# Weights, parameters and input laid out on the host and loaded by SyncE, channels first, in a kernel of feed-forward, attention and feed-forward

**Trace summary.** One profiled execution on the slowest core, in us unless ns is written; L12 is line 12 of the kernel. 1 busy time (PEld: TensorE's weight loads), 2 busy tenths in 40 slices (PEclk: granted clock), 3 DMA queues, 4 the chain that ended last, 5 costly groups with the idle time before them and its releaser, 6 DMA issues. The chain is left out here.

```text
span 594.1 us, 10971 instructions; the slowest of 8 cores (582.2 to 594.1 us)
## 1 busy us (share of the span) xinstructions
PE 455.8 (77%) x4280; PEld 288.7 (49%) x4280; DVE 402.6 (68%) x610; ACT 348.4 (59%) x570; POOL 188.2 (32%) x137
## 2 busy tenths in 40 slices
PE   5057899999999887525039999999966898888875
PEld 2045677777777665301013333433233676666654
DVE  3066888988888874758029989886027688768852
ACT  3035586877887867400016676676834477676763
POOL 9004885666665700420000000000002655145400
PEclk9658899999999999858559999999979799998996
DMA  7244001001001000121110000000001010010000
GB/s 184 13 114 122 19 21 36 10 20 35 22 19 29 19 1 2 55 85 81 79 45 1 2 2 1 1 0 2 1 2 36 19 29 19 12 26 19 11 5 19
DMA packets 13737, 18.08 MB, mean 30 GB/s; under 512 B 3868, under 2 KB 9158, under 8 KB 13470
## 3 DMA queue, kind: packets, MB, share of 16 engines
q1 hardware_dynamic: 13350, 17.33, 10.5%
q0 software_dynamic: 336, 0.04, 0.6%
HBM read 9.41 MB, written 1.61 MB: 19 GB/s over the span
## 5 line engine op out<-in xcount | busy, mean ns | idle before, releaser
L1645 ACT ACTIVATE att_probs<-psum 128x512 f32<-128x512 f32 (+1 forms) x128 | 83.2, 702 | 91.0 <-PE psum L1597 90.8
L1663 DVE TENSOR_REDUCE att_neg_half<-psum 128x1 f32<-128x512 f32 x160 | 102.5, 685 | 43.7 <-PE psum L1579 42.7
L660 POOL TENSOR_TENSOR f_h_low<-xs,f_h_high 64x256 fp32r<-64x256 f32 x16 | 11.3, 703 | 228.1 <-ACT f_h_high L933 227.6
L1597 PE MATMUL psum<-Q,K 128*128 128x256 bf16 (+1 forms) x256 | 47.4, 305 | 28.8 <-DMA Q<-att_m_rows 28.2
L678 POOL TENSOR_TENSOR f_rot<-f_rot 128x1024 f32<-128x1024 f32 x24 | 57.0, 2375 | 35.9 <-DVE f_rot L1088 35.3
L1579 PE MATMUL psum<-K,Q 128*128 128x512 bf16 x160 | 56.2, 410 | 15.6 <-DMA Q<-q_parts 13.7
L707 PE MATMUL psum<-wqkv_high,f_h_high 128*128 128x512 f32 x72 | 36.8, 510 | 30.6 <-DVE f_h_low L660 23.1
L688 POOL TENSOR_TENSOR f_rot<-f_rot,f_rnorm 128x512 f32<-128x512 f32 x48 | 51.6, 1095 | 24.0 <-ACT f_rnorm L961 21.7
L670 POOL TENSOR_TENSOR f_rot<-f_rot,f_inverse 128x1024 f32<-128x1024 f32 x21 | 39.8, 1896 | 43.2 <-DVE f_inverse L1119 43.2
L1597 PEld LDWEIGHTS psum<-Q,K 128*128 128x128 bf16 x256 | 22.6, 99 | 53.0 <-issue 30.6
L1607 PE MATMUL psum<-att_probs,vq 128*9 128x256 f32 (+1 forms) x512 | 46.9, 438 | 0.5 <-ACT att_probs L1645 0.5
(11 more groups left out here) (175 smaller groups left out, 1146.6 us busy)
## 6 DMA issues: line engine op xcount, KB each, us to landing
f_v_mix<-f_v_cur SPq DMA_DIRECT2D x48, 128.0 KB, 2.3
K<-k_parts SPq DMA_DIRECT2D x3, 576.0 KB
late_base<-in_rot SPq DMA_DIRECT2D x1, 1024.0 KB, 11.0
su_wqkv<-in_L_ffn_wqkv SPq DMA_DIRECT2D x1, 768.0 KB, 7.9
late_wqkv<-in_L_ffn_wqkv SPq DMA_DIRECT2D x1, 768.0 KB, 6.5
k_parts<-prj_parts_k SPq DMA_DIRECT2D x3, 256.0 KB, 2.0
late_w<-in_L_ffn_w SPq DMA_DIRECT2D x2, 341.0 KB
Q<-q_parts SPq DMA_DIRECT2D x1, 648.0 KB
```

The costliest lines, as they stand in the source:

```text
L1597: last = nc.tensor.matmul(e_slot(e)[:, h % 2, 0:columns(qc)], K[:, head(j, h), kt * P:(kt + 1) * P], Q[qc][:, head(j, h), :], start=True, ...
L1645: nc.scalar.activation(probs[:, g % 2, 2 * e:2 * e + 2, 0:columns(qc)], e_slot(e)[:, :, 0:columns(qc)], ACT.Exp, scale=float(DH) ** -0.5). ...
L1663: last = nc.vector.tensor_reduce(neg_half[:, j, row, kc:kc + 1], bank[:, :], AX.X, ALU.max, negate=True)
```

**Timings so far.**

| what | value |
| --- | --- |
| time, median of 3 executions | 591.79 us (590.46 to 592.6) |
| the profiled execution, its own time | 595.91 us |
| its span on the slowest core (core 5) | 594.1 us |
| spans of the eight cores | 582.2 to 594.1 us |
| core 7, the fastest: span, first instruction of feed-forward | 582.2 us, at 23.28 us |
| core 5: first instruction of feed-forward | at 31.69 us |
| busy on core 5 | PE 455.8, VectorE 402.6, ScalarE 348.4, GpSimd 188.2 us |
| DMA in the first 17 us of core 5 | 164 GB/s |
| SyncE, core 5: the second pair of small table loads | issued at 6.58 us, 5.39 us for two |
| SyncE, core 5: loads of late weights | issued from 31.66 to 47.22 us |
| first weights' conversion on ScalarE | starts at 10.10 us |

**Task.**

```python
def layer(x, ...):                       # one feed-forward layer, two of them in a row
    h = shift_token(x)                   # upper half of the channels from the token before
    q, k, v = split(h @ wqkv)
    q, k = rotary_xpos(l2norm(q) * q_scale, l2norm(k) * k_scale)
    x = x + local_attention(q, k, v) @ wo        # windows of 64 tokens and the 64 before
    h = shift_token(x)
    h = (h - mean(h)) / sqrt(var(h) + 1e-5) * ln_g + ln_b
    a, g = split(h @ w1 + b1)
    return x + (a * gelu(g)) @ w2 + b2

def attention(x):                        # 16 heads of 8; weights replaced by mean(|W|) * sign(W)
    q, k, v = binlinear(x, Wq, bq), binlinear(x, Wk, bk), binlinear(x, Wv, bv)
    return binlinear(softmax(q @ k.T * 8 ** -0.5) @ v, Wp, bp)

x = x + 0.5 * ffn(layernorm(x))          # x: 4 sequences x 1024 tokens x 128 channels, float32
x = x + attention(layernorm(x))
x = x + 0.5 * ffn(layernorm(x))
```

**Modification.** The host now lays out the input and the output with channels first, and every weight as it lies in the core's memory, padding included. The small parameters of all kinds lie side by side in one array, the centring matrix in one of its own. SyncE issues all loads, the late weights too, in the set-up stage, thirteen of 5.6 MB together; GpSimd issues none and clears no weight tiles. In set-up the transposes and their evictions are gone, the split of the first weights is shared by GpSimd (a third) and VectorE (two thirds), and GpSimd makes the bf16 identity and mask. In the last stage the transposes back and their copies are gone, and the result is stored as it lies.

```diff
+def small_parameters(inputs, half):
+
+
+    s = np.zeros((P, S_END), np.float32)
+    scales = np.empty((2, LAYERS, 2, FD), np.float32)
+    for q, name in enumerate(("L0_ffn_q_scale", "L0_ffn_k_scale")):
+        rows = np.asarray(inputs[name])
+        scales[0, :, q] = rows
+        scales[1, :, q, 0:FD // 2], scales[1, :, q, FD // 2:] = rows[:, FD // 2:], rows[:, 0:FD // 2]
+    s[:, S_SCALES:S_BV] = scales.reshape(1, -1)
+    s[:, S_BV:S_LN_G] = np.asarray(inputs["L0_attn_bv"])[None]
+    for at, name in ((S_LN_G, "L0_ffn_ln_g"), (S_LN_B, "L0_ffn_ln_b"), (S_B2, "L0_ffn_b2")):
+        s[:, at:at + LAYERS] = np.asarray(inputs[name]).T
+    b1 = np.zeros((LAYERS, 2, CH * HC), np.float32)
+    b1[:, :, 0:HID] = np.asarray(inputs["L0_ffn_b1"]).reshape(LAYERS, 2, HID)
+    s[0:HC, S_B1:S_ATT] = b1.reshape(LAYERS * 2 * CH, HC).T
+    for i, name in enumerate(("L0_attn_bq", "L0_attn_bk")):
+        s[:, S_ATT + i] = np.asarray(inputs[name]).reshape(H, DH).T.reshape(-1)
+    s[:, S_ATT + 2] = np.asarray(inputs["L0_attn_bp"])
+    s[:, S_SEL + half] = 1.0
+    return s
+
+
+def laid_out_weights(inputs):
+
+
+    w1 = np.zeros((P, LAYERS, 2, CH * HC), np.float32)
+    w1[:, :, :, 0:HID] = np.asarray(inputs["L0_ffn_w1"]).reshape(LAYERS, C, 2, HID).transpose(1, 0, 2, 3)
+    w2 = np.zeros((LAYERS, CH * HC, C), np.float32)
+    w2[:, 0:HID] = np.asarray(inputs["L0_ffn_w2"])
+    w2_rows = np.zeros((P, LAYERS, CH, C), np.float32)
+    w2_rows[0:HC] = w2.reshape(LAYERS, CH, HC, C).transpose(2, 0, 1, 3)
+    wo = np.asarray(inputs["L0_ffn_wo"]).reshape(LAYERS, 4, P, C).transpose(2, 0, 1, 3)
+    att = np.stack([np.asarray(inputs["L0_attn_" + name]) for name in ("Wq", "Wk", "Wv", "Wp")], axis=1)
+    wqkv = np.asarray(inputs["L0_ffn_wqkv"])
+    made = dict(w1=w1.reshape(P, LAYERS, W1), w2=w2_rows, wo=wo, att=att, wqkv0=wqkv[0], wqkv1=wqkv[1])
+    return {name: np.ascontiguousarray(w) for name, w in made.items()}
 
 
...
@@ -229,28 +278,17 @@
     def load(self, sp, a):
         m = self.m
 
-        for l in range(LAYERS):
-            sp.dma_start(self.w1[:, l, :].rearrange("p (g n) -> p g n", g=2)[:, :, 0:HID],
-                         a["L0_ffn_w1"][l].rearrange("p (g n) -> p g n", g=2)).then_inc(m.w_in, 16)
-            for k, count, n in W2_CHUNKS:
-                sp.dma_start(m.w2[0:n, l, k:k + count, :],
-                             a["L0_ffn_w2"][l, k * HC:k * HC + count * n, :].rearrange("(k p) c -> p k c", k=count)).then_inc(m.w_in, 16)
-            sp.dma_start(m.wo[:, l, :, :], a["L0_ffn_wo"][l].rearrange("(k p) c -> p k c", p=P)).then_inc(m.w_in, 16)
-        sp.dma_start(self.wqkv[:, :], a["L0_ffn_wqkv"][1]).then_inc(m.qkv_in[1], 16)
-        for i, name in enumerate(("Wq", "Wk", "Wv", "Wp")):
-            sp.dma_start(m.att_raw[:, i, :], a["L0_attn_" + name]).then_inc(m.aw_in, 16)
-
-        for i, name in enumerate(("L0_attn_bq", "L0_attn_bk")):
-            sp.dma_start(m.att_bias[:, i:i + 1], a[name].rearrange("(h d a) -> d h a", d=DH, a=1)).then_inc(m.att_in, 16)
-        sp.dma_start(m.att_bias[:, 2:3], a["L0_attn_bp"].rearrange("(p a) -> p a", a=1)).then_inc(m.att_in, 16)
-        sp.dma_start(m.bv_row[:, :], a["L0_attn_bv"].rearrange("(a n) -> a n", a=1).broadcast_to([P, C])).then_inc(m.att_in, 16)
-        sp.dma_start(m.sel[:, :], a["sel"]).then_inc(m.att_in, 16)
+        sp.dma_start(self.w1[:, :, :], a["w1"]).then_inc(m.w_in, 16)
+        sp.dma_start(m.wo[:, :, :, :], a["wo"]).then_inc(m.w_in, 16)
+        sp.dma_start(m.w2[:, :, :, :], a["w2"]).then_inc(m.w_in, 16)
+        sp.dma_start(self.wqkv[:, :], a["wqkv1"]).then_inc(m.qkv_in[1], 16)
+        sp.dma_start(m.att_raw[:, :, :], a["att"]).then_inc(m.aw_in, 16)
 
     def tensor(self, pe, step):
         if step == 2:
 
-            pe.wait_ge(self.m.w_in, 16 * LAYERS * (2 + len(W2_CHUNKS)))
-            pe.wait_ge(self.m.small_in, 16 * (3 + CH))
+            pe.wait_ge(self.m.w_in, 16 * 3)
+            pe.wait_ge(self.m.small_in, 16)
             for l in range(LAYERS):
                 for k in range(2 * CH):
                     i = l * 2 * CH + k
...
@@ -276,7 +314,8 @@
     def first_tables(self, dve):
 
 
-        dve.wait_ge(self.m.t_in, 16 * (1 + 2 * (1 + 2)))
+        dve.wait_ge(self.m.t_in, 16)
+        dve.wait_ge(self.m.small_in, 16)
         for k in range(2):
             last = self.tables(0, k)
         last.then_inc(self.tabled, 1)
...
@@ -391,91 +430,65 @@
             return semaphore(nc, m, ctx, name)
 
         N = T // 512
-        x_rows = sb("su_x_rows", [P, NT, C])
         consts = sb("su_consts", [P, C_END])
         wqkv = sb("su_wqkv", [P, 3 * INNER])
-        zeroed, ones, c_in, ready, x_tr, x_ev, high, low = (
-            sem(f"su_{n}") for n in ("zeroed", "ones", "c_in", "ready", "x_tr", "x_ev", "high", "low"))
+        ones, c_in, centre_in, high, low = (sem(f"su_{n}") for n in ("ones", "c_in", "centre_in", "high", "low"))
         x_in = [sem(f"su_x_in{n}") for n in range(N)]
         norm = LayerNorm(nc, m, ctx, "ln0", lambda n: m.X[:, n * 512:(n + 1) * 512], dst, [512] * N)
-        ctx.enter_context(nc.allow_non_contiguous_dma(reason="a few columns of parameters"))
         block = ctx.enter_context(nc.Block())
 
         @block.sync
         def _(sp):
+            sp.dma_start(m.centre[:, :], a["centre"]).then_inc(centre_in, 16)
+            for n in range(N):
+                at = slice(n * 512, (n + 1) * 512)
+                sp.dma_start(m.X[:, at], a["x_t"][:, at]).then_inc(x_in[n], 16)
+            sp.dma_start(wqkv[:, :], a["wqkv0"]).then_inc(m.qkv_in[0], 16)
+            sp.dma_start(late.base[:, :, :, :, :], a["rot"].rearrange("a p t q d -> p a t q d")).then_inc(m.t_in, 16)
+            sp.dma_start(m.small[:, :], a["small"]).then_inc(m.small_in, 16)
             sp.dma_start(consts[:, :], a["consts"]).then_inc(c_in, 16)
-            for n in range(N):
-                sp.dma_start(x_rows[:, 4 * n:4 * n + 4, :],
-                             a["L0_attn_x"][n * 512:(n + 1) * 512, :].rearrange("(t p) c -> p t c", p=P)).then_inc(x_in[n], 16)
-            sp.dma_start(wqkv[:, :], a["L0_ffn_wqkv"][0]).then_inc(m.qkv_in[0], 16)
-
-            sp.dma_start(late.base[:, :, :, :, :], a["rot"].rearrange("a p t q d -> p a t q d")).then_inc(m.t_in, 16)
-            for q, name in enumerate(("L0_ffn_q_scale", "L0_ffn_k_scale")):
-                rows = a[name].rearrange("(a l) d -> a l d", a=1)
-                sp.dma_start(late.scales[:, 0, :, q, :], rows.broadcast_to([P, LAYERS, FD])).then_inc(m.t_in, 16)
-                for h in range(2):
-                    o = 32 * h
-                    sp.dma_start(late.scales[:, 1, :, q, 32 - o:64 - o],
-                                 rows[:, :, o:o + 32].broadcast_to([P, LAYERS, 32])).then_inc(m.t_in, 16)
+            sp.dma_start(m.ident[:, :], a["consts"][:, C_ID:C_ID + P]).then_inc(c_in, 16)
+            late.load(sp, a)
 
         @block.gpsimd
         def _(pool):
             nc.gpsimd.memset(m.mean_ones[:, :], 1.0 / C)
             nc.gpsimd.memset(m.least[:, 0:1], -1e-24)
             nc.gpsimd.memset(m.least[:, 1:2], 1e-24)
-            nc.gpsimd.memset(m.eps[:, :], 1e-5).then_inc(ones, 1)
-            nc.gpsimd.memset(late.w1[:, :, :], 0.0)
-            nc.gpsimd.memset(m.w2[:, :, :, :], 0.0)
-            nc.gpsimd.memset(late.b1_raw[:, :, :], 0.0)
-            nc.gpsimd.memset(m.xs[:, :, 0:1], 0.0).then_inc(zeroed, 1)
-            pool.wait_ge(zeroed, 1)
-            pool.dma_start(late.ln_b[:, :], a["L0_ffn_ln_b"].rearrange("l p -> p l")).then_inc(m.small_in, 16)
-            pool.dma_start(late.ln_g[:, :], a["L0_ffn_ln_g"].rearrange("l p -> p l")).then_inc(m.small_in, 16)
-            pool.dma_start(m.b2_all[:, :], a["L0_ffn_b2"].rearrange("l p -> p l")).then_inc(m.small_in, 16)
-            for k in range(CH):
-                n = min(HC, HID - k * HC)
-                pool.dma_start(late.b1_raw[0:n, :, k::CH],
-                               a["L0_ffn_b1"].rearrange("l (g n) -> n l g", g=2)[k * HC:k * HC + n, :, :]).then_inc(m.small_in, 16)
-
+            nc.gpsimd.memset(m.eps[:, :], 1e-5)
+            nc.gpsimd.memset(m.xs[:, :, 0:1], 0.0).then_inc(ones, 1)
             pool.wait_ge(high, 1)
-            nc.gpsimd.tensor_tensor(m.wqkv_low[:, 0, :], wqkv[:, :], m.wqkv_high[:, 0, :].bitcast(FP32),
+            nc.gpsimd.tensor_tensor(m.wqkv_low[:, 0, 0:INNER], wqkv[:, 0:INNER], m.wqkv_high[:, 0, 0:INNER].bitcast(FP32),
                                     ALU.subtract).then_inc(low, 1)
+            pool.wait_ge(c_in, 16 * 2)
+            nc.gpsimd.tensor_copy(m.ident_b[:, :], consts[:, C_ID:C_ID + P])
+            nc.gpsimd.tensor_copy(m.mask[:, :, :], consts[:, C_MASK:].rearrange("p (a n) -> p a n", a=2))
 
         @block.scalar
         def _(act):
             nc.scalar.preload_act_table_set("natural_log_exp_and_others")
-            act.wait_ge(m.qkv_in[0], 16)
```

(110 more changed lines are left out.)

3 lines of the change are left out of this document (removed).

**After the run.** The edit saved 1.7% of the run time.

| | before | after |
| --- | --- | --- |
| time, median of four executions | 591.57 us (590.46 to 592.6) | 581.58 us (581.3 to 581.82) |
| ratio after to before | | 0.9825 (95% interval 0.98 to 0.9849) |
| profiled execution: time, slowest span | 595.91, 594.1 us | 581.34, 579.0 us |
| first instruction of feed-forward, mean of the eight cores | 26.73 us (23.28 to 31.69) | 16.57 us (16.05 to 17.41) |
| first feed-forward stage, mean of the cores | 209.2 us | 208.3 us |

Two executions in which a die ran at a lower clock, one of the kernel after at 612.54 us and one at 591.71 us in the run with the late weights back, count in the medians but not in the ranges. The last four rows are differences between the first instructions of the stages, the same instruction in both kernels, read on each core. The kernel is 10 us faster, and nearly all of that lies ahead of the first feed-forward stage.

The account below looks back on a forecast made before the run. Set-up was taken to bound the start, through a barrier held by GpSimd's parameter loads. Barrier at 16 us plus 559 to 562.5, less 1 at the end, gave 574 to 577.5; forecast 575.5 us, range 570 to 581.

Parts of the forecast that it names:

- its mechanism: At set-up, GpSimd's parameter loads hold the barrier; removing them and shortening the input's path brings it to 16 us.
- The wait: Barrier behind set-up, core 5: GpSimd's 1.8 KB fetch takes 22.9 us to land, ending near 31.5 us.
- The barrier after the change: End of set-up: split of first weights and GpSimd's constants behind the rotary table keep it near 15 to 16; taken as 16 us.
- The fear of blocking: Set-up: SyncE's issues block with 5.6 MB queued at 160 GB/s; barrier near 33 us, time 594 us; chance of slower 0.02.
- The late weights: Feed-forward stage: their issues leave it for set-up, but nothing there waited long, so no gain credited.
- The end: Last stage: the output needs no transpose and copy, from 590.88 to 591.84 us, so 1.0 us goes.
- The sum: Whole kernel, slowest core: 16 plus 559 to 562.5, less 1, gives 574 to 577.5 us; 575.5 taken.
- the rest of the run behind the barrier: From barrier to end of span: 558.9 us on core 7 and 562.4 on core 5, middle stages unchanged.

**Why the prediction was wrong by six microseconds, though its mechanism held.**

The main cause of the 10 us: six fetches of small parameters, 1.0 to 1.8 KB each and gathered element by element, held the barrier behind set-up, the point at which all engines wait for each other. With those fetches put back on GpSimd's queue in the kernel after, nothing else changed, the time rose from 581.58 to 589.29 us and feed-forward started at 23.9 us in place of 16.6 us on the mean of the cores; with them alone replaced in the kernel before by one load of an array laid out by the host, it fell from 591.95 to 585.45 us.

Point by point:

- The wait. The prediction said that one fetch of 1.8 KB on GpSimd's queue held the barrier until it had landed, near 31.5 us on the slowest core. The wait was right and the landing is 30.8 us, as the fetch was issued at 7.9 us: on each of the eight cores the next stage started 0.9 us after this fetch had landed, which took 14.5 us on one core and 22.9 us on another. The Trainium skill, Perfetto Trace Analysis, section DMA Instruction — SWDGE (GPSIMD), says that the profiler's window of such an instruction ends when its descriptors are made, not when the data has moved. The trace agrees: the window of the last fetch ended at 12.0 us on every core, its landing came at 22.4 to 30.8 us.
- What the prediction left out of the wait. The fetches also slow what is loaded beside them. With them back on GpSimd's queue a constant on SyncE's queue landed at 19.1 to 21.8 us in place of 14.8 to 16.1 us.
- The barrier after the change. Forecast 16 us, measured 16.57 us on the mean and 16.72 us on the slowest core. What sets it is a constant queued behind the rotary table, as forecast.
- The fear of blocking. A time of 594 us was the strongest way to slower, from issues that might block with 5.6 MB queued; at the 160 GB/s that the prediction used that takes 35 us and not its 33. On the slowest core no issue took over 0.8 us. Issues do block on pieces of a few bytes: with the six tiny fetches appended to SyncE's queue one issue of 1.8 KB took 8.1 us, and the time was 589.43 us.
- The late weights. No gain was credited to their earlier issue, and with them put back at the head of feed-forward the time was 581.06 us, the same.
- The end. Forecast 1.0 us for the transpose and copy of the result; measured 3.2 to 2.2 us from the last addition to the end of the span. But the time outside the span grew: it is 1.8 us in all 34 executions with recorded spans of the kernels that store rows (1.75 to 1.85) and 2.45 us on the mean of 29 executions of those that store the result as it lies (1.75 to 3.17). So about 0.6 of the 1.0 us is lost again; why is open.
- The sum. This is the step that failed: "16 plus 559 to 562.5, less 1, is 574 to 577.5 for the slowest core; I take 575.5 us". Two of its terms were mis-sized. First, the rest of the run behind the barrier was taken from two cores, the fastest and the one that started last, and 560.5 us less 1.0 us was used. Over all eight cores of the kernel before it is 558.9 to 563.6 us. The slowest core is that with the longest rest once all start alike, and 563.6 less 1.0 is 562.6 us; the slowest core after took 562.3 us (579.0 less 16.72), 2.8 us more than was used. Second, the sum is a span and was given as a time: the profiled execution of after took 581.34 us with a slowest span of 579.0 us, 2.3 us outside the span (1.8 us before). With the barrier's 0.7 us these make 5.8 of the missed 6.1 us.

The spread of the first term goes with the clock that TensorE was granted. In the kernel after, from attention's output projection to the end, the three cores with a mean clock of 0.89 or 0.90 took 159.2 to 160.1 us, and the five with 0.92 to 0.94 took 156.0 to 157.1 us. Which core draws the lower clock differs from one execution to the next: the slowest spans of the three executions in the range were on cores 7, 3 and 1. So the maximum of eight stays some 3.3 us above their mean, before (587.1 and 590.4 us over 19 executions) as after (576.0 and 579.3 us), and a gain is better worked out on means.

Counted so, with what is known now, the numbers come nearer: the start moves from 26.73 to about 16 us on the mean of the cores, 10.7 us, the end by 1.0 us, and 591.8 less 11.7 is 580.1 us. The prediction saw a drop of 16 us because the profiled execution's core 5 had the slowest landing of the eight, and its span, 594.1 us, with 1.8 us outside it, was 4 us above the median time. The single gain of the slowest core in one execution is not the gain of the median.

What is not settled: of the rest behind the barrier, 3.1 us shorter on the mean (561.6 to 558.5 us), 1.0 us is the end. Another 0.9 us lies in the first feed-forward stage and does not look like chance: the stage took 209.1 to 209.2 us in the three kernels with the old layout of the late weights and 208.0 to 208.5 us in the four with the new one, 208.0 us also with their loads back at its head. The layout of these weights may be the reason; it was not isolated. The remaining 1.2 us or so is at least in part which cores drew the higher clock: five of eight finished the last part in under 158 us in the profiled execution of after, none before. The means over 19 and three executions differ by 11.1 us (587.1 and 576.0 us), the profiled pair by 13.3 us. The mean clock of a whole span does not show this, as the wait lowers it too: ahead of the start it was 0.87 on the mean of the cores before and 0.97 after, and 0.55 on core 5 before from 17 to 31 us, where TensorE did nothing.

**What to carry to other kernels.**

Behind a barrier, do not look only for the last busy engine. In these runs GpSimd's queue held it until its last fetch had landed, SyncE's until its last issue had ended. Subtract the issue-to-landing time from the restart on each core; if the difference is the same on all, that load is the first suspect, and a run in which only that load is moved or removed decides. Parameters of a few bytes per partition belong in one array laid out by the host and loaded as contiguous rows; moving the tiny fetches to another queue only changed whether their landing or their issue was waited for (589.29 and 589.43 us). Price a change from means over the cores and from the median time, add what lies outside the span, and treat the slowest core of one execution as a draw.

**What the runs showed of the hardware.**

On seven of eight cores casts on VectorE lasted until GpSimd had finished issuing a DMA. Timeline of VectorE, kernel before, core 5.

```profile
8.28 0.69 DVE L462 COPY X<-psum 128x512 f32<-128x512 f32 x1 [1.39 <-PE psum L474]
8.88 3.19 DVE L463 CAST ident_b<-su_consts 128x128 bf16<-128x128 f32 x1
9.02 3.20 DVE L464 CAST mask<-su_consts 128x256 bf16<-128x256 f32 x1
```

The view of GpSimd's issuing line, the same core, durations in ns as minimum, median and maximum.

```profile
L437 POOL DMA_DIRECT2D late_b_raw<-in_L_ffn_b x3: 1137/1162/4107, 5.6 to 7.9; - x3
```

The cast of 128x128 took 3.19 us and ended at 12.07 us, just behind GpSimd's issue of 4.11 us from 7.92 to 12.03 us; on six other cores, where it began at 8.8 to 11.7 us, it ended at 12.07 to 12.10 us. On the last, where it began at 7.99 us, right at the start of that issue, it was not held and took 0.22 us. With GpSimd's fetches replaced by one load on SyncE's queue it took 0.22 us on all eight. The copy out of PSUM, in the same stretch, was not held (0.69 us). The Trainium skill, SBUF — State Buffer, section Who interferes with whom, says that a cast of VectorE can use a pair of ports that it shares with GpSimd, and that whoever issues first has the pair for the whole instruction while the other is fully blocked. The trace agrees on the seven cores, with VectorE as the one that waits; on the eighth, where the cast began 0.07 us behind GpSimd's issue, it shows no block. It cost nothing here, as the barrier was held longer by the landing.

The second is the issue time on SyncE of the kernel after: 0.43 to 0.7 us for loads of 256 KB to 1 MB, and, in the run with the tiny fetches appended, 7.6 to 9.1 us by core for one of 1.8 KB in pieces of four bytes behind 5.6 MB of queued loads.

The third is what held the barrier: on all 16 cores of two kernels whose GpSimd fetches were issued at 7.9 and at 6.05 us the next stage started 0.8 to 0.9 us after the last of these had landed, while a load of 768 KB that SyncE had issued landed 5.5 us after the start.
